# The first stage and the scatter of layer 0 in one block, edge types spread over partitions by TensorE, and G zeroed in parts

## The edit

The first block is moved into the block of the scatter; no barrier stands between the two any more. Its temporaries lie in the last part of the memory of G, and G is zeroed in five parts: cells 0 to 15000 by ScalarE and 15000 to 26816 by GpSimd at once, 3200 cells by VectorE behind the coefficients, 5376 cells by GpSimd when the type rows have been read, and the 5120 cells under h0 by ScalarE when h0 has been stored. Types are loaded once into four partitions, converted to fp32r on VectorE, spread over 128 partitions by eleven matmuls with a 4x128 selection matrix, and compared by VectorE out of PSUM, in eleven pieces of 512 columns that are interleaved with the statistics of x. Gathers wait for the stores of h0 and for the flag. The diff, with the allocation of small temporaries, the moved checks and the general path left out:

```diff
--- before.py
+++ after.py
@@ -53,6 +53,10 @@
 HALF = 512 // (QT * NB)
 TINY = 1e-18
 EPS = 1e-5
+CELLS = KC * NB * NPAD
+H0_AT = CELLS - NT * D
+ET_AT = H0_AT - TQ * P
+TEMP_AT = ET_AT - P - 4 * 512 - 1024
 
 
 def wait(eng, sem, value):
@@ -107,207 +111,21 @@
...
-            etype_b = sbuf(st, "etype_b", [P, CHUNKS, TCH * P], I32)
-            type_hot = sbuf(st, "type_hot", [P, CHUNKS, TCH * P])
...
-                    eng.wait_ge(idx_in, 48)
...
-                    for c in range(CHUNKS):
-                        eng.wait_ge(type_in[c], 16 * QT)
-                        eng.tensor_scalar(type_hot[:, c, :], etype_b[:, c, :], rel_id[:, :], None,
-                                          ALU.is_equal).then_inc(hot, 1)
...
-                    eng.wait_ge(wc_in, 16 * QT)
-                    for c in range(CHUNKS):
-                        eng.wait_ge(hot, c + 1)
-                        for g in range(TCH):
-                            h, col = divmod(g, HALF)
-                            mm = eng.matmul(coef_ps[:, c, h, col * QT * NB:(col + 1) * QT * NB],
-                                            type_hot[:, c, g * P:(g + 1) * P],
-                                            wc[:, :, :].rearrange("p q b -> p (q b)"),
-                                            start=True, stop=True)
-                            if g in (HALF - 1, TCH - 1):
-                                mm.then_inc(coef_mm, 1)
...
-                    types = etype.rearrange("(c j q e) -> c q j e", c=CHUNKS, q=QT, e=P)
-                    for c in range(CHUNKS):
-                        for q in range(QT):
-                            rows = etype_b[q * R:(q + 1) * R, c, :].rearrange("p (j e) -> p j e", e=P)
-                            eng.dma_start(rows, types[c, q].partition_broadcast(R))\
-                                .then_inc(type_in[c], 16)
...
+            sbuf(st, "g_head", [P, TEMP_AT])
+            small = sbuf(st, "small", [P, 1024])
+            hot = sbuf(st, "hot", [P, 4, 512])
+            sel_r = sbuf(st, "sel_r", [QT, P], F32R)
+            with ExitStack() as types:
+                et = sbuf(types, "et", [QT, TQ * P], I32)
+            et_r = sbuf(st, "et_r", [QT, TQ * P], F32R)
...
+    flat = G[:, :, :, :].rearrange("p c b n -> p (c b n)")
+    HOTS = -(-TQ // QT)
...
+    ps = psum(st, "l0_ps", [P, BANKS, 512])
+    base_ps = ps[:, 0, :]
+    far_ps = ps[:, 1, :]
+    type_ps = ps[:, 2:4, :]
+    coef_ps = ps[:, 4:8, :]
...
+    A_CUT = 15000
+    stored = 32 * (NT // 2)
+
+    def cols_of(n):
+        return slice(n * 512, min((n + 1) * 512, TQ * P))
 
     def gathers(eng, rows_free, per_tile):
         for t in range(T):
@@ -365,8 +250,6 @@
             eng.indirect_dma_start(rows[:, q, :], None, h0_rows,
                                    bass.IndirectOffsetOnAxis(ap=src_idx[:, t:t + 1], axis=0))\
                 .then_inc(rows_in[q], 16)
-            if t == ROWS - 1:
-                eng.memset(zero_part(2), 0.0).then_inc(g_zero, 1)
 
...
-    def zero_part(part):
-
-        cuts = [0, KC * NB * 3 // 8, KC * NB * 3 // 4, KC * NB]
-        return G[:, :, :, :].rearrange("p c b n -> p (c b) n")[:, cuts[part]:cuts[part + 1], :]\
-            .rearrange("p m n -> p (m n)")
-
...
+        @block.sync
+        def _(eng):
+            eng.dma_start(dst_idx[:, :], dst_t).then_inc(idx_in, 16)
+            eng.dma_start(et[:, :].rearrange("q (m e) -> q m e", e=P),
+                          etype.rearrange("(m q e) -> q m e", q=QT, e=P)).then_inc(type_in, 16)
+            for i in range(NT // 2):
+                for own in NP_CUTS:
+                    eng.dma_start(x1[own, 2 * i:2 * i + 2, :], x_v[own, 2 * i:2 * i + 2, :])\
+                        .then_inc(x_in[i], 16)
+            for t in range(0, NT, 2):
+                eng.wait_ge(h_at, t + 2)
+                for own in NP_CUTS:
+                    eng.dma_start(h0_v[own, t:t + 2, :], h0[own, t:t + 2, :]).then_inc(h_out, 16)
+            eng.wait_ge(h_out, stored)
+
         @block.gpsimd
         def _(eng):
...
+            eng.memset(sel, 1.0).then_inc(made, 1)
+            eng.wait_ge(made, 6)
+            eng.affine_select(out=sel, in_=sel, compare_op=ALU.is_ge, fill=0.0, base=0,
+                              pattern=[[1, P]], channel_multiplier=-R).then_inc(made, 1)
+            eng.wait_ge(made, 7)
+            eng.affine_select(out=sel, in_=sel, compare_op=ALU.is_ge, fill=0.0, base=R - 1,
+                              pattern=[[-1, P]], channel_multiplier=R).then_inc(made, 1)
+            eng.memset(flat[:, A_CUT:TEMP_AT], 0.0).then_inc(g_zero, 1)
+            eng.wait_ge(type_mm, HOTS)
+            eng.memset(flat[:, ET_AT:H0_AT], 0.0).then_inc(g_zero, 1)
+            eng.wait_ge(flag_at, 2)
             general = eng.value_load(wide[0:1, 0:1], min_val=0, max_val=1)
+            eng.wait_ge(idx_in, 32)
+            eng.wait_ge(h_out, stored)
...
+            eng.dma_start(src_idx[:, :], src_t).then_inc(idx_in, 16)
+            eng.dma_start(norm_sb, norm_t).then_inc(norm_in, 16)
+            eng.wait_ge(consts, 6)
+            for q in range(QT):
+                eng.dma_start(wc[q * R:(q + 1) * R, q, :], w_comp).then_inc(wc_in, 16)
             eng.wait_ge(zero_at, 1)
-            part = zero_part(1)
-            n = part.shape[1]
-            eng.activation(part, zero[:, :].to_broadcast([P, n]), ACT.Copy).then_inc(g_zero, 1)
+            eng.activation(flat[:, 0:A_CUT], zero[:, :].to_broadcast([P, A_CUT]), ACT.Copy)\
+                .then_inc(g_zero, 1)
+            eng.wait_ge(stat, 2 * NT)
+            eng.activation(std, mv[:, :, 1:2].squeeze(2), ACT.Sqrt, bias=eps).then_inc(std_at, 1)
+            for t in range(NT):
+                eng.wait_ge(norm_at, 2 + t)
+                eng.activation(h0[:, t, :], h0[:, t, :], ACT.Relu).then_inc(h_at, 1)
+            eng.wait_ge(h_out, stored)
+            eng.activation(flat[:, H0_AT:CELLS], zero[:, :].to_broadcast([P, NT * D]), ACT.Copy)\
+                .then_inc(g_zero, 1)
 
         @block.tensor
         def _(eng):
+            def broadcast(n):
+                wait(eng, hot_at, n - 1)
+                cols = cols_of(n)
+                w = cols.stop - cols.start
+                eng.matmul(type_ps[:, n % 2, 0:w], sel_r[:, :], et_r[:, cols],
+                           start=True, stop=True).then_inc(type_mm, 1)
+
+            eng.wait_ge(base_done, 2)
+            eng.wait_ge(consts, 1)
+            eng.matmul(base_ps[:, 0:T], ones, base_f, start=True, stop=True).then_inc(base_at, 1)
+            eng.wait_ge(type_at, 2)
+            broadcast(0)
+            broadcast(1)
+            eng.wait_ge(wc_in, 16 * QT)
+            for n in range(HOTS):
+                eng.wait_ge(hot_at, n + 1)
+                for j in range(cols_of(n).stop // P - n * QT):
+                    g = n * QT + j
+                    c, k = divmod(g, TCH)
+                    h, col = divmod(k, HALF)
+                    mm = eng.matmul(coef_ps[:, 2 * c + h, col * QT * NB:(col + 1) * QT * NB],
+                                    hot[:, n % 4, j * P:(j + 1) * P],
+                                    wc.rearrange("p q b -> p (q b)"), start=True, stop=True)
+                    mm.then_inc(coef_mm, 1)
+                if n + 2 < HOTS:
+                    broadcast(n + 2)
+                if n == 1:
+                    eng.wait_ge(check, 5 + (REST > 0))
+                    eng.wait_ge(made, 2)
+                    eng.transpose(far_ps[0:1, 0:P], far1, ident[:, :]).then_inc(far_t, 1)
+
+            eng.wait_ge(flag_at, 2)
             general = eng.value_load(wide[0:1, 0:1], min_val=0, max_val=1)
+            eng.wait_ge(coef_at, 2 * CHUNKS)
             with eng.If(general == 0):
...
+            def type_rows(n):
+                cols = cols_of(n)
+                w = cols.stop - cols.start
+                eng.wait_ge(type_mm, n + 1)
+                wait(eng, coef_mm, (n - 3) * QT)
+                eng.tensor_scalar(hot[:, n % 4, 0:w], type_ps[:, n % 2, 0:w], rel_id, None,
+                                  ALU.is_equal).then_inc(hot_at, 1)
+
+            def statistics(t):
+                eng.wait_ge(x_in[t // 2], 32)
+                eng.bn_stats(stats[:, t, :], x1[:, t, :]).then_inc(stat, 1)
+
...
             eng.memset(zero[:, :], 0.0).then_inc(zero_at, 1)
+            eng.wait_ge(idx_in, 32)
+            eng.tensor_scalar(dst_row[:, :], dst_idx[:, :], 0.0, None, ALU.max)\
+                .then_inc(base_done, 1)
+            eng.wait_ge(base_done, 1)
+            eng.tensor_copy(base_f, dst_row[0:1, :]).then_inc(base_done, 1)
+            eng.wait_ge(made, 8)
+            eng.tensor_copy(sel_r[:, :], sel).then_inc(type_at, 1)
+            eng.wait_ge(type_in, 16)
+            eng.tensor_copy(et_r[:, :], et[:, :]).then_inc(type_at, 1)
+            eng.tensor_scalar(rel_id_i, rel_id_i, R - 1, None, ALU.bitwise_and).then_inc(base_done, 1)
```

(172 more changed lines are left out.)

127 lines of the change are left out of this document (removed).

## The computation

```python
h = jnp.maximum(_layernorm(x, axis=-1), 0.0)
weight = jnp.einsum('rb,bio->rio', w_comp, bases)        # 32 types from 8 bases
h_rel = jnp.einsum('ni,rio->rno', h, weight)
msg = h_rel[etype, src] * norm
x = x + jax.ops.segment_sum(msg, dst, num_segments=1250) + h_bias
...
# layer 1: gathers per edge, a two-layer MLP per edge, segment_sum, a node MLP, layer norm, x + result
```

## The kernel as it stood

| what | value |
|---|---|
| time of the profiled execution | 1563.46 us |
| its span in the trace | 1561.6 us |
| granted TensorE clock, mean | 0.955 |
| busy PE / DVE / ACT / POOL | 88% / 65% / 59% / 32% |
| first block ends, first gather issues | 50.7 us |
| last gather issues | 272.3 us |
| L373, products of the scatter, 1344 of 128x128 | 188.3 us busy, 287 ns each |
| L393, addition of a PSUM bank (128x512) to G, 168 | 115.5 us busy, 687 ns each |
| L365, gathers, 168 | 163.2 us busy, 972 ns each |

### One profiled run, no edit

One profiled execution on the slowest core, in us unless ns is written; L12 is line 12 of the kernel. 1 busy time (PEld: TensorE's weight loads), 2 busy tenths in 40 slices (PEclk: granted clock), 3 DMA queues, 4 the chain that ended last, 5 costly groups with the idle time before them and its releaser, 6 DMA issues. The chain is left out here.

```text
span 1561.6 us, 24123 instructions
## 1 busy us (share of the span) xinstructions
PE 1380.9 (88%) x7439; PEld 1156.4 (74%) x7439; DVE 1011.0 (65%) x1828; ACT 926.8 (59%) x811; POOL 497.1 (32%) x513
## 2 busy tenths in 40 slices
PE   2588888799899694899999999999999999995994
PEld 2577777577677473678888888888888888874773
DVE  4587777543344663677777777777777777762346
ACT  1300000233333232799999999999899999983662
POOL 0577777300000103333333333333333333202520
PEclk9899999899999796899999999999999999996997
DMA  9377777222222345322332332233232332203002
GB/s 208 90 206 203 207 206 205 80 75 75 65 76 74 116 132 155 96 87 85 94 100 86 87 92 85 85 92 100 82 90 84 90 90 86 59 1 109 1 0 66
DMA packets 70939, 157.01 MB, mean 101 GB/s; under 512 B 12998, under 2 KB 18758, under 8 KB 70894
## 3 DMA queue, kind: packets, MB, share of 16 engines
q0 software_dynamic: 26880, 88.10, 19.6%
q1 hardware_dynamic: 37414, 64.42, 13.9%
q10 hardware_dynamic: 6600, 3.95, 1.4%
HBM read 143.56 MB, written 12.87 MB: 100 GB/s over the span
## 5 line engine op out<-in xcount | busy, mean ns | idle before, releaser
L1213 POOL DMA_INDIRECT X<-xa_rows,src_idx x168 | 161.8, 963 | 550.8 <-DVE U L1094 431.7
L934 PE MATMUL pz<-w_hi,h_hi 128*128 128x512 f32 x672 | 273.2, 407 | 0.0
L543 ACT ACTIVATE g_hi<-G 128x625 fp32r x64 | 46.5, 727 | 368.1 <-PEq L550 217.7
L934 PE MATMUL pz<-w_hi,h_lo 128*128 128x512 f32 x672 | 263.7, 392 | 0.0
L934 PE MATMUL pz<-w_lo,h_hi 128*128 128x512 f32 x672 | 262.8, 391 | 0.0
L373 PE MATMUL l_ps<-S,rows 128*128 128x128 f32 x1344 | 188.3, 287 | 40.9 <-DMA rows<-h_rows,src_idx 20.2
L1094 DVE TENSOR_TENSOR U<-U,X 128x2048 f32<-128x2048 f32 x84 | 192.2, 2288 | 34.4 <-ACT U L1023 34.2
L373 PEld LDWEIGHTS l_ps<-S,rows 128*128 128x128 f32 x1344 | 165.5, 195 | 63.7 <-issue 40.1
L365 POOL DMA_INDIRECT rows<-h_rows,src_idx x168 | 163.2, 972 | 99.7 <-PEq L416 49.0
L941 PEld LDWEIGHTS pg<-one,U 128*128 128x128 f32 x1344 | 172.2, 197 | 17.6 <-DVE U L1094 6.4
L1099 DVE TENSOR_TENSOR h_lo<-pt,h_hi 128x512 fp32r<-128x512 f32 x168 | 115.7, 689 | 96.6 <-ACT h_hi L1029 76.3
(11 more groups left out here) (155 smaller groups left out, 2378.4 us busy)
## 6 DMA issues: line engine op xcount, KB each, us to landing
coef<-in_bases SPq DMA_DIRECT2D x64, 256.0 KB, 2.6
ea<-in_edge_attr SPq DMA_DIRECT2D x84, 128.0 KB, 2.6
wx<-xb_parts SPq DMA_DIRECT2D x168, 64.0 KB, 1.8
xb_parts<-parts_b SPq DMA_DIRECT2D x10, 448.0 KB
etype_b<-in_etype ACTq DMA_DIRECT2D x8, 336.0 KB, 12.2
rows<-h_rows,src_idx POOLq DMA_INDIRECT x168, 3.7
dst_b<-in_dst_e SPq DMA_DIRECT2D x42, 64.0 KB, 2.3
X<-xa_rows,src_idx POOLq DMA_INDIRECT x168, 3.7
```

The source lines that it names most:

```text
L934: mm = eng.matmul(pz2[:, k % 2, :], part[:, k % 2, c * P:(c + 1) * P], w[:, c, :], start=(n == 0), stop=(n == 3 * KC - 1))
L1213: eng.indirect_dma_start(X[:, s, k * D:(k + 1) * D], None, xa_rows, bass.IndirectOffsetOnAxis(ap=src_idx[:, t:t + 1], axis=0))\
```

## On the chip

New time over old: 0.9949, so faster.

The changed kernel takes 1555.93 us (median of 5 runs, 1555.27 to 1556.59); the kernel before takes 1564.68 us on the same chip (1561.65 to 1564.84). The ratio is 0.9949, 95% interval 0.9934 to 0.9963: faster by 8.75 us, where 21 us were forecast. The profiled execution took 1556.59 us and its span is 1554.6 us.

The account below looks back on a forecast made before the run. Up to about 280 us a serial head, then GpSimd's chain of gathers, was taken to bound the kernel. Gains of 13 + 8.6 - 0.5 = 21 us, all on the path, gave 1543.5 us, range 1538 to 1550.

Parts of the forecast that it names:

- GpSimd's zeroing in the head: Zeroing of G on GpSimd, moved from between the gathers to before them; no cost to the head was booked.
- VectorE's added work: Ahead of the normalisation: converting the types, perhaps 5 us, and eight comparisons out of PSUM, about 5 us.
- The 13 us for the head: Before the first gather: h0 in DRAM at about 37.5 us, first gather at 38 us, 13 us earlier.
- the conversion: On VectorE ahead of the normalisation: converting 5376 types costs 3.2 us, perhaps 5 us.
- the comparisons: On VectorE ahead of the normalisation: eight comparisons out of PSUM, up to 0.69 us each, about 5 us.
- What the stores were to pay back: At the stores of h0: having the DMA engines alone repays part of VectorE's added work; no separate size given.
- The other two repayments: In the head: statistics no longer wait for x, and ScalarE issues no etype loads before the square root; unsized.
- The 8.6 us for the zeroing moved out of the gathers: In the gather chain: GpSimd's zeroing moves from between gathers to before them, gaining another 8.6 us.
- The 0.5 us for a start not quite ready: At the scatter's start: last part of G and S tiles ready at about 43 us; 0.5 us taken off.
- The other side: Gather chain stretched by layout or clock: 0.14 us more per tile costs 23.5 us, giving 1567 us; slower: 0.02.

## Looking back

### Why the prediction was wrong

The forecast was faster by 21 us (1543.5 us, range 1538 to 1550); measured are 8.75 us (1555.93 us). The direction was right, the size was not. The step that failed is that GpSimd's zeroing in the head was taken as free; beside it the head itself was put 5 us too short.

**The main cause.** GpSimd's new zeroing of 11816 cells runs from 2.58 to 12.51 us, and in that time VectorE can't finish its computation of dst_row (128x168, int32, out of and into SBUF): 9.07 us instead of 0.25. It is VectorE's first work behind the first load, so conversion, comparisons, statistics, normalisation, stores of h0 and all gathers stand behind it. With those cells zeroed on ScalarE and nothing else moved, dst_row took 0.25 us, the first gather issued at 43.5 us instead of 48.7, the last at 257.3 instead of 263.9, and the time was 1547.46 us: ratio to before 0.9892 (0.9875 to 0.9908) against 0.9949 (0.9934 to 0.9963) for the change. That time lies inside the stated range, so this one hold is what put the measured time outside it. The prediction costed VectorE's added work and took GpSimd's and ScalarE's zeroing in the head as free. The Trainium skill has the rule that this step lacked: "SBUF — State Buffer", section "Who interferes with whom", says that a VectorE copy, cast or tensor_scalar in a two-port mode and a GpSimd instruction take one shared port pair whole, and the later one blocks until the other is done. The trace agrees in that the held instruction is a tensor_scalar and ended 0.1 us behind the memset; ScalarE's zeroing, which ran on to 17.6 us, held nothing that came behind, and VectorE's work out of PSUM was not held by GpSimd's later memset. The rule does not fit where the memset was cut in eight: blocked for one instruction at a time, VectorE would have got in after a piece of 1.3 us, and it was held for 9.36 us. No row names the mode the held instruction ran in, so that it is the ports is not shown.

**The 13 us for the head.** The forecast was that h0, the normalised rows that the gathers read, is in DRAM at 37.5 us and the first gather issues at 38, since the coefficient matmuls and the end of the block leave the path. That they leave it is right. With no zeroing in the head at all the first gather issued at 42.9 us, where the kernel before had it at 50.7: the merged head gives 7.8 us, not 13, even with VectorE free. Two terms were missing. The types come late: with the early zeroing on ScalarE, a free VectorE waited 3.8 us for their load and began the conversion at 7.8 us. And TensorE paces the pieces: 2.57 us for one spreading matmul and four coefficient matmuls, against about 2 us of work on VectorE for a comparison and two statistics, so that VectorE waits 0.62 us for most pieces, 5.8 us over eight waits, of which the last, 1.9 us, is behind the normalisation and so costs h0 nothing. The waits ahead of h0 come to 3.8 and 3.9 us; about 2 us of that is won back because dst_row is computed at 3.4 us and not at 5.5, which leaves the 5 us by which the head was put too short. With the spreading matmul issued ahead of the coefficient matmuls the waits fell to 2.7 us and the first gather came 1.7 us sooner, but the last only 0.4 us, and the time was the same within its interval (1548.55 and 1547.46 us), so that the waits cost time at the end is not shown. I had priced the comparisons (0.69 us forecast, 0.75 measured) and the conversion (3.2 forecast, 2.94 measured) well, and not the chain that they hang in. With the memset on GpSimd 7.8 us fell to 2.0 us at the first gather.

**What the stores were to pay back.** The prediction counted it as a gain that the stores have the DMA engines alone. From the first store's issue to the last landing it took 10.8 us before (25.80 to about 36.6 us) and 10.8 us after (37.04 to 47.8 us): nothing. The other two repayments came: the statistics wait for no x (2.6 us before), and the square root begins at once behind the statistics, where before ScalarE was still issuing loads of the types and began its step 2.8 us later.

**The 8.6 us for the zeroing moved out of the gathers.** The prediction booked GpSimd's memset between the gathers at its own length. The number was near by luck, the reason was not right. In the kernel before, with GpSimd's part zeroed by ScalarE and the gathers unbroken, the last gather moved by 2.0 us only and the time by a ratio of 0.9988 (0.9977 to 0.9998): the additions to G began at 71.6 us, and with eight buffers the gathers stood still for 6.85 us (the additions began 1.3 us later than before, since ScalarE took longer, so a little more than 2.0 us may be in it). What the change gives is that G is zero before the first product exists. Put back late in the merged kernel, the zeroing cost 6.7 us at the last gather against the kernel with the early zeroing on ScalarE (264.0 and 257.3 us).

**The sum as measured, at the last gather.** Merged head with a free VectorE: 8.3 us sooner (272.3 to 264.0). G zeroed early: 6.7 us more (to 257.3). VectorE held by GpSimd: 6.6 us back (to 263.9). That leaves 8.4 us of 8.75 in the time. The marks are of single executions whose gather chains differ by up to 1.5 us, so each term is good to about that; in the times the hold is 8.5 us and the early zeroing 6.3 us.

**The 0.5 us for a start not quite ready** was too little. The first gather took 2.93 us in place of 1.12 and ended 1.12 us behind a memset on VectorE that ran beside it. With VectorE's memset of 3200 cells moved behind the S tiles it took 1.22 us, and the second gather followed it 1.7 us sooner; what that is worth in the time, one execution can't say.

**The other side**, a slower chain of gathers, did not come: from the second gather to the last it is 1.277 us for each (51.95 to 263.9 us over 166), as it was before the change behind the memset (69.47 to 272.3 us over 159, 1.276 us).

### What to carry to other kernels

Work that is moved under another stage is free only if it leaves the critical engine alone: look in the trace whether the first instruction on the path kept its length, and give a long memset to an engine beside which it does, here ScalarE in place of GpSimd. Cutting the memset in eight pieces did not free VectorE. And before booking a removed instruction as its own length, look for what else the next stage waits for: here the additions waited for the same zeroing, so giving the memset between the gathers to ScalarE gave 2 us of 8.6.

### What the runs showed of the hardware

- Eight GpSimd memsets of 1.32 us that follow each other at once (10.21 us in all) held a VectorE tensor_scalar as long as one of 9.93 us did: it took 9.36 us and never got in between two of them. The length is set by the memset's end and not by the instruction: where it began at 3.18 us in place of 3.54, it took 9.44 us and ended at 12.62 us again.
- Not every VectorE instruction is held: three `tensor_tensor` that read PSUM took 1.51 us beside a GpSimd memset of 4.58 us, and 1.51 us with no memset beside them.
- GpSimd's and VectorE's memsets run beside each other without loss: in the kernel with late zeroing VectorE's took 12.72 us from 47.28 us, and GpSimd's 8.56 us from 52.94 us, with 7.1 us in common. That is 0.837 and 0.845 ns for a cell; apart from each other, in the changed kernel, VectorE's memset of 3200 cells took 0.853 ns for a cell and GpSimd's of 5376 took 0.852.
- The first gather of the stream, issued while a VectorE memset ran, took 2.79 to 3.44 us in four kernels and ended 1.12 us behind that memset each time (in the changed kernel 51.65 against 50.53 us), and 1.1 to 1.2 us where no memset ran at its start. Gathers issued later in the stream beside a VectorE memset took 0.96 us. Why only the first is held stays open.
- TensorE's granted clock was full (2.4 GHz) over the first 250 us of the changed kernel. In the kernel before it stood at half (0.50, 1.2 GHz) from 70 to 76 us; TensorE had stood idle from 65 us on and began again at 74 us. The gathers behind it took 1.276 us each there and 1.277 us in the changed kernel.
